# Edge loop of a graph attention layer: the closing addition, then the tile's first group, then the node tile's averaging and statistics

## The diff under test

VectorE: `sums` is split into `close` (the closing addition, which also frees ps_sum) and `average` (all the rest). `close` stays ahead of the first group; behind the first group come `scale_outer` of tile t-2 and then `average` of t-1. `scale_inner` moves from behind the first to behind the second group, and `choose` comes ahead of `lift`. ScalarE: `root_inner` moves behind the first group with a preload of the Exp table of its own, and `centre` moves from before the second to before the third group.

```diff
@@ ScalarE, tile
                 if old >= 1:
                     finish.norm_inner(act, t - 1)
-                    finish.root_inner(act, t - 1)
-                    if old >= 2:
-                        finish.root_outer(act, t - 2)
+                if old >= 2:
+                    finish.root_outer(act, t - 2)
                     act.preload_act_table(ACT.Exp)
                 for g in range(NG):
                     m, n = g % 2, GROUPS[g]
                     if g == 1 and old >= 1:
-                        finish.centre(act, t - 1)
+                        finish.root_inner(act, t - 1)
+                        act.preload_act_table(ACT.Exp)
                     if g == 1 and old >= 2:
                         finish.norm_outer(act, t - 2)
                         finish.turned(act, t - 2, ps_t)
                     if g == 2 and old >= 1:
+                        finish.centre(act, t - 1)
                         finish.lower(act, t - 1)
@@ VectorE, tile
                 if old >= 1:
-                    finish.sums(dve, link, t - 1, ps_sum)
+                    finish.close(dve, t - 1, ps_sum)
                 for g in range(NG):
                     group(t, g, head)
-                    if g == 0 and old >= 1:
-                        finish.scale_inner(dve, link, t - 1)
                     if g == 0 and old >= 2:
                         finish.scale_outer(dve, link, t - 2)
+                    if g == 0 and old >= 1:
+                        finish.average(dve, link, t - 1)
+                    if g == 1 and old >= 1:
+                        finish.scale_inner(dve, link, t - 1)
+                    if g == 1 and old >= 2:
+                        finish.choose(dve, link, t - 2, ps_route)
                     if g == 1 and old >= 1:
                         finish.lift(dve, link, t - 1)
-                    if g == 1 and old >= 2:
-                        finish.choose(dve, link, t - 2, ps_route)
@@ VectorE, after the loop
-            finish.sums(dve, link, FULL, ps_sum)
+            finish.close(dve, FULL, ps_sum)
+            finish.average(dve, link, FULL)
@@ Finish
-    def sums(self, dve, link, a, ps_sum):
+    def close(self, dve, a, ps_sum):
+        dve.wait_ge(self.sum_done, a * NG + NG)
+        dve.tensor_tensor(self.num[:, :], one(self.acc[:, bass.ds(a, 1), :]), ps_sum[:, 0:SUM], ALU.add).then_inc(self.added, 1)
+
+    def average(self, dve, link, a):
         num = self.num[:, 0:D]
         heads = num.rearrange("p (h d) -> p h d", d=HD)
-        dve.wait_ge(self.sum_done, a * NG + NG)
-        dve.tensor_tensor(self.num[:, :], one(self.acc[:, bass.ds(a, 1), :]), ps_sum[:, 0:SUM], ALU.add).then_inc(self.added, 1)
         dve.wait_ge(self.added, a + 1)
```

## The computation

```python
hh = (x @ W).reshape(n, H, D)                       # n 6250, H 8, D 32
scores = leaky_relu(s_src[src] + s_dst[dst], 0.2)
e = exp(scores - segment_max(scores, dst)[dst])
alpha = e / segment_sum(e, dst)[dst]
out = segment_sum(hh[src] * alpha[:, :, None], dst).reshape(n, H * D)
out = out + x
out = (out - mean(out)) / sqrt(var(out) + 1e-5) * gamma + beta
x = x + elu(out)
# then: layer norm of x, gate logits, top 2 of 16 experts, expert FFN, layer norm, residual
```

## Where the time went without the edit

| | |
|---|---|
| time, median of 3 | 3359.55 us |
| profiled execution's span | 3356.0 us |
| busy: TensorE matmul, VectorE, ScalarE, GpSimd | 53%, 50%, 30%, 55% |
| edge loop's place in the span | slices 3 to 33 of 40, about 53.5 us a tile |
| gathers, 1666 | 948 ns each on GpSimd |
| one load of ScalarE's function table | 1.28 us |
| VectorE idle before the closing addition | 692.2 us over 49 tiles |

### Profiler output for the unedited kernel

How to read it: one execution, slowest core, us unless ns; L and a number is a source line. 1 busy time by engine, 2 the same in 40 slices (tenths; PEclk the granted TensorE clock), 3 DMA queues, 4 the chain that set the end, 5 groups by cost and what they waited for, 6 DMA issues and landing times. The chain is left out here.

```text
span 3356.0 us, 43456 instructions
## 1 busy us (share of the span) xinstructions
PE 1788.4 (53%) x9190; PEld 1461.1 (44%) x9191; DVE 1682.9 (50%) x3940; ACT 1018.8 (30%) x2031; POOL 1847.4 (55%) x1944
## 2 busy tenths in 40 slices
PE   6243544545444454544545444454544535999985
PEld 5133433434333343433434333343333434898974
DVE  7454554645445454554645545454554542333346
ACT  4232323233232332323223232332323312333442
POOL 2456656666565665656666565665656523555520
PEclk9676777767777776777777777777777767999987
DMA  5443434434343343443434343343433336333343
GB/s 185 115 122 96 123 112 113 118 105 122 105 123 117 105 119 105 124 115 107 119 105 124 106 121 115 107 120 102 125 117 107 118 82 202 101 102 102 106 158 120
DMA packets 179756, 393.55 MB, mean 117 GB/s; under 512 B 52144, under 2 KB 100576, under 8 KB 173448
## 3 DMA queue, kind: packets, MB, share of 16 engines
q0 software_dynamic: 93984, 273.52, 28.5%
q1 hardware_dynamic: 69512, 105.33, 10.1%
q10 hardware_dynamic: 16224, 14.30, 1.6%
HBM read 356.52 MB, written 36.47 MB: 117 GB/s over the span
## 5 line engine op out<-in xcount | busy, mean ns | idle before, releaser
L1265 POOL DMA_INDIRECT gat<-table,idx x1632 | 1546.7, 948 | 996.0 <-issue 448.7
L1362 PE MATMUL ps_sum<-msg,hot 128*128 128x264 f32 x3332 | 1075.0, 492 | 1051.4 <-DVE msg L1409 793.1
L1362 PEld LDWEIGHTS ps_sum<-msg,hot 128*128 128x128 f32 x3332 | 814.4, 250 | 1253.9 <-issue 1069.4
L1409 DVE TENSOR_TENSOR msg<-gat,ps_weight 128x2304 f32<-128x2304 f32 x196 | 473.4, 2415 | 401.3 <-ACT ps_weight L1321 392.5
L1560 DVE TENSOR_TENSOR num<-acc,ps_sum 128x264 f32<-128x264 f32 x49 | 21.0, 429 | 692.2 <-remote 681.2
L1277 ACT ACTIVATE hotT<-dst_row,neg_id 128x4352 bf16<-128x4352 int16 x48 | 188.3, 3922 | 283.1 <-remote 255.1
L1679 ACT ACTIVATE std<-var 128x1 f32<-128x1 f32 x49 | 9.9, 203 | 832.3 <-DVE var L1571 832.3
L1406 DVE TENSOR_TENSOR hot<-ps_own,rel 128x1152 f32<-128x1152 f32 x196 | 251.0, 1280 | 0.0
L1348 PE MATMUL ps_look<-dst_split,hotT 128*128 (+1 forms) x1666 | 80.2, 191 | 276.9 <-ACT hotT L1279 264.2
L2089 PE MATMUL ps_ht<-xT,w_t 128*128 128x128 f32 x1712 | 213.4, 278 | 3.6 <-issue 1.7
L2089 PEld LDWEIGHTS ps_ht<-xT,w_t 128*128 128x128 f32 x1712 | 201.8, 194 | 7.9 <-issue 4.3
(11 more groups left out here) (397 smaller groups left out, 2056.5 us busy)
## 6 DMA issues: line engine op xcount, KB each, us to landing
dst_row<-dst_half SPq DMA_DIRECT2D x49, 1088.0 KB
gat<-table,idx POOLq DMA_INDIRECT x1666
b_t<-in_L_ffn_b_dram ACTq DMA_DIRECT2D x107, 128.0 KB
w_sb<-in_L_ffn_w_dram SPq DMA_DIRECT2D x6, 2048.0 KB, 12.4
listing<-list_f SPq DMA_DIRECT2D x736, 0.5 KB
back<-chosen SPq DMA_DIRECT2D x5, 1792.0 KB, 7.6
table<-rows SPq DMA_DIRECT2D x49, 128.0 KB, 1.7
y_rows<-y SPq DMA_DIRECT2D x49, 128.0 KB
```

The source lines that it names most:

```text
L1265: pool.indirect_dma_start(gat[:, GSTART[g] + k, :], None, table, bass.IndirectOffsetOnAxis(ap=idx[g][:, k:k + 1], axis=0)).then_inc(landed ...
L1362: last = pe.matmul(ps_sum[:, 0:SUM], hot[:, m, k, :], msg[:, m, k, :], start=(g == 0 and k == 0), stop=(g == NG - 1 and k == n - 1))
L1409: dve.tensor_tensor(msg[:, m, 0:n, 0:D].rearrange("p j (h d) -> p j h d", d=HD), gat[:, j:j + n, 0:D].rearrange("p j (h d) -> p j h d", d=HD),
```

## A guess before measuring

The prediction took a ring through SyncE to bound each tile: list copy to transfers 3.4, transfers 26.1, row issue 2.9, row 10.7, next list copy 10.4, 53.5 us together. The change adds zero on it: 3358 us, between 3338 and 3368.

## On the chip

Faster: a run takes 2.5% less time than it did.

The changed kernel takes 3277.2 us (median of 4 runs, 3270.87 to 3286.33) against 3360.45 us: a ratio of 0.975, 95% interval 0.9726 to 0.9774, 83 us less.

What follows compares the result with a forecast made beforehand.

Steps and rivals of the forecast that it cites:

- forecast of no change: Whole kernel: 3358 us predicted, between 3338 and 3368; chance 0.62 of staying within 0.2%.
- about 2.4 us of small operations: VectorE, top of the tile: chained operations move behind the first group, which begins at about 1539.1 instead of 1541.6.
- a ring through SyncE: Edge loop: list copy, 16 list transfers, next destination row, hotT, last messages, list copy set the tile's 53.5 us.
- the 2.9 us from the transfers to the row's issue: SyncE: link of the claimed ring between the list transfers' end and the next destination row's issue, about 2.9 us.
- the 10.7 us from the row's issue to the start of hotT: SyncE to ScalarE: link of the claimed ring, taken as the destination row's landing; 0.1 us there is 5 us over 48 tiles.
- what stands behind the closing addition was off the path: Between the last group's sum and the row's landing: the moved work has slack, so the sum on the path is zero.
- two more table loads: ScalarE: one more table load in each direction, 2 x 1.28 us, while it would otherwise wait for TensorE.
- ScalarE's spare time before hotT: ScalarE, before hotT: 5.8 us a tile to spare; the slack moves by 2 us or so, the ring keeps its length.

## Review

### Why the forecast of no change was wrong

The main cause: the edge loop's pace is set by a ring through GpSimd's gathers, and the work that the change moved stood on it. From VectorE's closing addition of a tile (the one that frees TensorE's sum), over the first group's scores and messages (7.9 us before) and TensorE's sum of them, after which the gathers go on (7.8 us), 9 gathers back to back (13.6 us) and 17 more (24.1 us) lead to the next closing addition: 53.5 us. Each row of gathers is followed by a wait for a semaphore of TensorE, and while gathers run back to back that semaphore is recorded late: for the last sum 23.9 us behind the start of the 17 gathers, though the sum's own matmuls have their recorded end 8.45 us before that. The change takes the chained averaging and statistics out of the first stretch, which becomes 5.4 us. The proof is a pair of runs with the same extra 2.5 us of VectorE work in the changed kernel: between the closing addition and the first group it costs the whole gain and a little more (3377.0 us; the kernel before 3359.7), at the end of the tile, ahead of the closing addition, nothing (3271.4 us; the changed kernel 3277.2). With four gathers of the 17 left out in each tile the kernel before took 3125.1 us: 235 us less, or 4.9 us a tile (52.89 to 48.03 in the mean), in a stretch that became 5.6 us shorter.

- That about 2.4 us of small operations leave the stretch between the closing addition and the first group, and that the first messages and the gathers behind them come sooner: right, 2.5 us.
- That a ring through SyncE sets the pace (VectorE's copy of the list, 16 list transfers, the next destination row, hotT, the last group's messages, the list again), so that work ahead of the first group costs nothing: this is the step that failed. The durations added up to 53.5 us because all stretches of one period do, whichever of them wait; the 2.9 us from the transfers to the row's issue were themselves taken from a period of 53.5 us. In the trace that issue comes 1.75 us behind the transfers, at 1555.75 us, and hotT starts 11.8 us behind it:

```profile
1555.75 0.11 SPq L1243 DMA_DIRECT2D dst_row<-dst_half  x1
...
1567.57 3.92 ACT L1277 ACTIVATE hotT<-dst_row,neg_id 128x4352 bf16<-128x4352 int16 x1 [5.81 <-remote]
```

One link was open: the forecast took the 10.7 us from the row's issue to the start of hotT (ScalarE's one-hot matrix of the destinations) for the row's landing. In the trace of before the row's last landing is recorded at 1561.56 us where hotT starts at 1567.57, and in the other tiles whose landings are recorded the last record lies 3.9 to 6.6 us ahead. With the row issued ahead of the list transfers the kernel took 3361.1 us, the time of before. The profile had the warning: from tile to tile, the issue of the row lay between 8.9 and 11.8 us ahead of hotT, but ScalarE's wait before hotT was 5.7 to 6.0 us in each. A wait that doesn't follow its supposed cause has another. In every tile of the loop hotT began 0.12 us behind the record of TensorE's look-up semaphore (1514.00 and 1514.12 us in one), for which it waits as well.
- That what stands behind the closing addition was off the path, since spare time lay around it: wrong, and for the same reason. "Remote", a release that the profile can't put down to an instruction, stood at the 14.2 us wait before the closing addition, at the one of the gathers that ended 0.7 us later, and at hotT's, and the forecast did not ask what it was. All three were ends of waits on TensorE's semaphores while the gathers ran back to back.
- That the changed kernel's two more table loads of ScalarE (1.28 us each) cost nothing: not shown by a run of its own. The loads stayed in both kernels with the extra work, which differ by 106 us, so the gain doesn't hang on them. In the traced tile of the changed kernel ScalarE's next result behind the second load (y) is there at 1556.49 us, 2.2 us before TensorE is through with the first sum and takes it (1558.74), so no cost is seen there.
- That ScalarE's spare time before hotT would grow by 2 us: it grew from 5.8 to mostly 11.5 us, since SyncE issues the row later, and in most tiles the row ends this wait now. It is still hidden: with the row at its latest, the last sum ends with the gathers. How much is left was not tried.

The gain is smaller than 47 times 2.5 us (118 us). The rest is in the first group's sum: until the gathers go on it takes 7.26 us in the mean of 43 tiles before and 7.88 after. Here TensorE's clock differs. The kernel before has tiles of two kinds in turn, the changed one nearly always has one kind. Busy time of TensorE, its weight loads, VectorE, ScalarE and GpSimd in the 7 us behind the first messages, then the granted clock, DMA share and GB/s; two neighbouring tiles of before, then two of after:

```profile
1546.70:1553.70 7.00, 6.94 (x20) 5.50 (x21) 2.92 (x8) 1.20 (x2) 3.79 (x4) 0.61 0.28 80
1600.20:1607.20 7.00, 6.58 (x32) 5.42 (x32) 3.29 (x9) 1.96 (x6) 4.14 (x5) 0.77 0.29 80
```

```profile
1551.70:1558.70 7.00, 6.96 (x20) 5.51 (x21) 4.50 (x13) 2.09 (x3) 3.97 (x4) 0.60 0.37 100
1602.90:1609.90 7.00, 6.87 (x19) 5.42 (x20) 4.60 (x14) 2.09 (x3) 3.98 (x4) 0.60 0.36 99
```

At a mean clock of 0.61 the next result of TensorE reaches ScalarE (the copy into yT) 7.2 us behind the messages, at 0.77 after 6.1 us. Before, the two take turns (6.7 us in the mean); after, it is 6.7 to 7.5 us in all 43 tiles (7.3 in the mean). That is 0.6 us a tile. With 0.1 us more in the last stretch, 2.5 less 0.7 are the 1.8 us measured. TensorE had been idle from about 1530.4 to 1546.8 us ahead of the first of these tiles, and its clock stood at the lower of its two levels, 1.2 of 2.4 GHz, as it began. In all four the sum begins at that level (0.50). The clock reaches 1.00 between 5 and 6 us into the sum in the first tile of before and in both of the changed kernel, and about 3 us into it in the second tile of before. The Trainium skill, "TensorE: Matmul & The Clock Gate", section "What's actually happening", has the two levels too, half clock after idleness; this trace agrees (0.50 in 1592.2 to 1600.1 us, where TensorE does nothing). Why the changed kernel keeps to the slower kind stays open.

### What to carry to other kernels

Stretches that add up to the period prove no ring: test each link by whether its wait changes from pass to pass with its supposed cause, and look for the engine that restarts at constant distances (here GpSimd, 13.6 and 24.1 us, whatever VectorE did between). In this loop, what stood between the release of the sum and the messages that let the gathers go on cost most of its length per pass (2.5 us taken out gave 1.8), and the same work ahead of the wait for the last sum was free; look for such a place, or put it behind the first group. Where an engine waits for a result while gathers run back to back, count the gathers first: here four gathers less took 5.6 us off VectorE's wait, although TensorE began and summed as before.

### What the runs showed of the hardware that was not expected

TensorE's semaphore updates are recorded late while gathers run back to back. The trace's own records of the semaphore of the sums, beside the modelled end of the matmul that raises it, kernel before (us):

```
group                   matmul's recorded end   semaphore's record   late
second (9 gathers run)        1509.60                1513.85          4.25
third (just restarted)        1515.02                1515.04          0.02
last  (17 gathers run)        1530.13                1538.58          8.45
first (4 gathers done)        1553.67                1553.69          0.02
```

VectorE's and ScalarE's updates in the same stretch are recorded 0.01 us behind their instructions. How late TensorE's come goes by the number of gathers in the row: the first record comes 12.8 us behind the start of a row of 9 (1501.03 to 1513.85) and 23.9 us behind the start of the row of 17 (1514.65 to 1538.58), 1.4 us a gather in both, 1.9 and 2.9 us behind GpSimd's last instruction of the row. With 13 gathers for 17 VectorE's release came 5.6 us sooner. In a tile of 58.0 us in the kernel that issues the destination row early, 18 gathers ran in a row from 631.53 us, and the look-up's update is recorded 18.2 us behind its matmul's recorded end (638.66 to 656.88): 25.4 us for 18, again 1.4 us each. Whether the update is held or the matmul really ends late, and by what path the gathers do this, stays open; no run tells it apart. The Trainium skill, "Perfetto Trace Analysis", section "Summary: the profiler window per engine type", says that TensorE's end is an estimate, that the propagation of its semaphore is hidden, and that for DMAs whose descriptors GpSimd makes, as it does for these gathers, the data movement is hidden. These rows, with up to 8.45 us from the recorded end to the semaphore's record, agree with the first two and don't tell them apart. For the gathers, the rows give 0.95 us of work each at a pitch of 1.25 us, and the stretch of 17 lasted 24.1 us, 1.4 us each.

SyncE was slowed in the same stretches: two list transfers of the kernel before that follow each other in the row of 17 gathers are 4.94 us apart (1527.95 and 1532.89 us), and behind it 1.21 us (1538.86 and 1540.07).
